# Cross-attention with a mixture of experts: the first batch's tokens are sent to their experts by indirect DMA, and GpSimd's arithmetic ahead of the loop moves

## The edit

The first batch's output projection is made in units 10 to 13, its normalisation, turning, logits and choice of expert in the last units. After the loop, each token's slot is worked out (expert times 128 plus its rank; spare rows for tokens past the capacity), four indirect DMAs send the rows to a DRAM buffer ordered by slots, the buffer is loaded back, turned and split, and each expert multiplies only its own 128 rows. The results go to DRAM, and four indirect DMAs fetch each token's row. The second batch is still multiplied with all experts. To make room, `probs` has four slots for six, and tiles are placed anew. Ahead of the loop, ScalarE and VectorE split the first weights, VectorE makes the low parts of the second half's context, and GpSimd's bias adds go into units 2 to 5.

```diff
-        P_SLOTS = 6
+        P_SLOTS = 4
...
+            sp.wait_ge(rows_sent, 16 * NTB)
+            sp.dma_start(rows[:, :, :], sent_rows[0:SPARE, :].rearrange("(e p) n -> p e n", p=PART)).then_inc(rows_loaded, 16)
+            sp.wait_ge(rows_made, E // 2)
+            sp.dma_start(made_rows.rearrange("(e p) n -> p e n", p=PART), made[:, :, :]).then_inc(rows_stored, 16)
...
@@ gpsimd @@
-            pool.wait_ge(wqk_loaded, 32)
-            nc.gpsimd.tensor_tensor(wqk_h[:, :, :, :], wqk_raw[:, :, :, :], one.unsqueeze(3).broadcast_to([PART, KT, 2, GW]),
-                                    ALU.mult).then_inc(wqk_high, 1)
...
+            pool.wait_ge(x_normed, 2)
             for g in range(TURNS):
                 low_turned(0, g)
             for half in range(HALVES):
                 add_swapped(0, half)
-            for g in range(CTX_TURNS):
-                low_turned(1, g)
             pool.wait_ge(x_normed, 2 * BATCH)
             pool.wait_ge(consts_loaded, 80)
-            for t in range(NT):
-                last = nc.gpsimd.tensor_tensor(x_sb[:, t, :], x_sb[:, t, :], bo_b[:, :], ALU.add)
-            last.then_inc(bias_added, 1)
             for w in range(1, UNITS):
                 for half in range(HALVES):
                     add_swapped(w, half)
+                if 2 <= w < 2 + NT // 2:
+                    for t in range(2 * (w - 2), 2 * (w - 2) + 2):
+                        last = nc.gpsimd.tensor_tensor(x_sb[:, t, :], x_sb[:, t, :], bo_b[:, :], ALU.add)
+                    last.then_inc(bias_added, 1)
...
+            pool.wait_ge(rows_zeroed, 16)
+            pool.wait_ge(slots_made, 1)
+            for t in range(NTB):
+                pool.indirect_dma_start(sent_rows, bass.IndirectOffsetOnAxis(ap=to_slot[:, t:t + 1], axis=0),
+                                        x_1n0[:, t, :], None).then_inc(rows_sent, 16)
+
+            pool.wait_ge(rows_stored, 16)
+            for t in range(NTB):
+                pool.indirect_dma_start(got[:, t, :], None, made_rows,
+                                        bass.IndirectOffsetOnAxis(ap=from_slot[:, t:t + 1], axis=0)).then_inc(rows_got, 16)
...
@@ vector, ahead of the loop @@
             x_stats(1)
+            low_qk_weights(0)
             ctx_stats(1)
+            low_v_weights(0)
             normalise_rows(1)
...
             stats_again(1)
+            low_ctx(0)
+            low_ctx(1)
             normalise_x_again(1)
+            low_ctx(2)
             low_k(0, 0)
+            low_ctx(3)
             low_k(0, 1)
...
@@ vector, after the loop @@
+            choose_slots()
+            for g in range(4):
+                low_W(g)
             invert_sums(LAST)
...
+            for g in range(4):
+                low_rows(g)
+            for t in range(NTB + 2, NT):
+                add_part(t)
+            x1_stats()
+            for ep in range(2):
+                make_rows(ep)
+            x1_normalise()
+            for ep in range(2, E // 2):
+                make_rows(ep)
+            low_x1T()
             choose(1)
+            weigh_tokens()
             add_experts(NTB)
+            add_experts(NTB + 1)
+            finish_first()
+            add_bias(NTB)
+            add_bias(NTB + 1)
+            add_experts(NTB + 2, with_bias=True)
+            add_experts(NTB + 3, with_bias=True)
...
@@ tensor @@
+            def wo_first(t):
+
+                pe.wait_ge(wo_loaded, 64)
                 pe.wait_ge(heads_normed, PAIRS)
+                pe.wait_ge(den_copied, FIRST_WO + t)
+                for r in range(PAIRS):
+                    last = nc.tensor.matmul(den_ps[:, 0:DIM], attn_T[:, r, t * PART:(t + 1) * PART], wo_pair(r),
+                                            start=(r == 0), stop=(r == PAIRS - 1))
+                last.then_inc(wo_first_done, 1)
...
+            def turn_sent(g):
+
+                k, h = divmod(g, 2)
+                pe.wait_ge(rows_loaded, 16)
+                pe.wait_ge(W_low, E)
+                for n in range(4):
+                    last = nc.tensor.transpose(psum[:, g, n * PART:(n + 1) * PART], rows[:, 4 * h + n, k * PART:(k + 1) * PART],
+                                               ident[:, :])
+                last.then_inc(rows_turned, 1)
+
+            def weigh_sent(ep):
+                pe.wait_ge(rows_low, 4)
+                for e in (2 * ep, 2 * ep + 1):
+                    cols = slice(e * CAP, (e + 1) * CAP)
+                    terms = [(a[:, k, cols], w_[:, k, e, :]) for k in range(KT) for a, w_ in
+                             ((rowsT_h, WT_h), (rowsT_h, WT_l), (rowsT_l, WT_h))]
+                    for n, (a, w_) in enumerate(terms):
+                        last = nc.tensor.matmul(psum[:, ep, e % 2 * DIM:(e % 2 + 1) * DIM], a, w_,
+                                                start=(n == 0), stop=(n == len(terms) - 1))
+                last.then_inc(rows_weighed, 1)
...
             sum_probs(LAST)
+            ranks(0)
+            for g in range(4):
                 turn_W(g)
             pe.wait_ge(o_copied, UNITS)
             pe.wait_ge(den_copied, UNITS)
             wo_part(NTB)
             wo_part(NTB + 1)
+            for g in range(4, E):
                 turn_W(g)
+            for g in range(4):
+                turn_sent(g)
+            wo_part(NTB + 2)
+            wo_part(NTB + 3)
             wo_last()
+            for ep in range(E // 2):
+                weigh_sent(ep)
+            turn_x1()
             gate_logits(1)
+            experts(NTB)
             ranks(1)
+            experts(NTB + 1)
+            turn_weights()
+            experts(NTB + 2)
+            experts_bias()
+            experts(NTB + 3)
```

More of the change, by code:

```diff
@@ L123, in xattn_moe_kernel @@
         rank_w = sb("rank_w", [PART, E])
+        shifted, expd, first, weight = [sb(name, [PART, NT, E]) for name in ("shifted", "expd", "first", "weight")]
+        zeros = sb("zeros", [PART, DIM])
+        slot0_of = sb("slot0_of", [PART, E])
+        spare_i = sb("spare_i", [PART, NTB], I32)
+        spare = sb("spare", [PART, NTB])
+        keep = sb("keep", [PART, NTB, E])
+        slot_e = sb("slot_e", [PART, NTB, E])
+        kept = sb("kept", [PART, NTB])
+        gate_kept = sb("gate_kept", [PART, NTB])
+        slot = sb("slot", [PART, NTB])
+        slot_any = sb("slot_any", [PART, NTB])
+        to_slot = sb("to_slot", [PART, NTB], I32)
+        from_slot = sb("from_slot", [PART, NTB], I32)
         logit = sb("logit", [PART, NT, E])
@@ L140, in xattn_moe_kernel @@
         WT_l = over("WT_l", [PART, KT, E, DIM], ctx_space + w_bytes, FP32R)
[L141 to L152, removed]
+        W_nat = over("W_nat", [PART, E * KT, DIM], raw_space)
+        late = [over(f"late_{n}", [PART, KT, BATCH * N], x_space + n * 4 * KT * BATCH * N) for n in range(2)]
+        x_1n0 = over("x_1n0", [PART, NTB, DIM], cos_space)
+        x_1T0 = over("x_1T0", [PART, KT, N], cos_space + 4 * S)
+        kb = 1024
+        x_1 = over("x_1", [PART, NTB, DIM], k_space)
+        x_1n = over("x_1n", [PART, NTB, DIM], k_space + 4 * kb)
+        x_1T = over("x_1T", [PART, KT, N], k_space + 8 * kb)
+        x_1Th = over("x_1Th", [PART, KT, N], k_space + 12 * kb, FP32R)
+        acc = over("acc", [PART, NT, DIM], k_space + 16 * kb)
+        rows = over("rows", [PART, E, DIM], k_space + 24 * kb)
+        rowsT_h = over("rowsT_h", [PART, KT, E * CAP], k_space + 32 * kb, FP32R)
+        rowsT_l = over("rowsT_l", [PART, KT, E * CAP], k_space + 40 * kb, FP32R)
+        made = over("made", [PART, E, DIM], k_space + 48 * kb)
+        got = over("got", [PART, NTB, DIM], k_space + 56 * kb)
+        x_1Tl = over("x_1Tl", [PART, KT, N], k_space + 60 * kb, FP32R)
+        acc_odd = over("acc_odd", [PART, 2, DIM], rot_space)
+        weight_T = over("weight_T", [E, N], rot_space + 4 * kb)
         psum = es.enter_context(nc.psum_tensor("psum", [PART, 8, BANK], FP32))
@@ L297, in _ @@
                     turn_sums(u - 1)
+                if u == PAIRS:
+                    sp.wait_ge(q_done, PAIRS)
+                    for h in range(2):
+                        for k in range(KT):
+                            r = 4 * h + 2 * k
+                            sp.dma_start(late[h][:, k, 0:N].rearrange("p (r n) -> p r n", n=DIM),
+                                         Wo_v[:, r:r + 2, :]).then_inc(wo_loaded, 16)
                 if w == LAST:
@@ L301, in _ @@
                     sp.wait_ge(k_done, HALVES * UNITS)
-                    sp.dma_start(wo_sb[:, :, :], Wo_v).then_inc(tail_loaded, 16)
+                    sp.wait_ge(v_done, V_PIECES * GROUPS)
                     sp.dma_start(W_nat[:, :, :], W_v).then_inc(W_loaded, 16)
+                    for h in range(2):
+                        sp.dma_start(late[h][:, :, N:2 * N],
+                                     b[4 * h:4 * h + 4, :].rearrange("(o k e) n -> o k (e n)", o=1, k=KT)
+                                     .broadcast_to([PART, KT, 2 * DIM])).then_inc(biases_loaded, 16)
```

(190 more changed lines are left out.)

247 lines of the change are left out of this document (116 added, 131 removed).

## The computation

```python
x = x + xattn(layernorm(x), ctx_1024, ...)      # x (2, 512, 256), ctx (2, 1024, 256)
x = x + moe(layernorm(x), wg, W, b)             # 8 experts of 256x256
# xattn: 16 heads of 64; q from x, k and v from ctx, rope on k
attn = softmax(clip((q @ k.T) / 8, -11, 11))
out = (attn @ v) @ Wo + bo
# moe: T = 2 * 512 tokens, so the capacity of an expert is C = T / 8 = 128
probs = softmax(xt @ wg); idx = argmax(probs)
locations = cumsum(one_hot(idx)) - one_hot(idx)
mask = one_hot(idx) * (locations < C)
gate = sum(probs * mask)
out = gate * (xt @ W[idx].T + b[idx])           # zero for tokens past the capacity
```

## Baseline

| what | before |
|---|---|
| median of 3 runs | 495.24 us (495.11 to 497.58) |
| profiled execution, its own time | 496.77 us |
| its span | 494.7 us |
| TensorE busy | 457.2 us, 92% |
| VectorE busy | 408.5 us, 83% |
| ScalarE busy | 238.7 us, 48% |
| GpSimd busy | 145.5 us, 29% |
| chain that ended last | TensorE 81%, VectorE 6%, GpSimd 3%, DMA 3% |

### Profiler output for the unedited kernel

How to read it: one execution, slowest core, us unless ns; L and a number is a source line. 1 busy time by engine, 2 the same in 40 slices (tenths; PEclk the granted TensorE clock), 3 DMA queues, 4 the chain that set the end, 5 groups by cost and what they waited for, 6 DMA issues and landing times.

```text
span 494.7 us, 7075 instructions
## 1 busy us (share of the span) xinstructions
PE 457.2 (92%) x2540; PEld 293.7 (59%) x2540; DVE 408.5 (83%) x678; ACT 238.7 (48%) x320; POOL 145.5 (29%) x174
## 2 busy tenths in 40 slices
PE   0367699999999999999999999999998999999997
PEld 0357456565555656555555656555554656988875
DVE  5988988888888888998888889888878665778876
ACT  1556645556555755555555655565554442612000
POOL 4668822240513223150522223151422200000000
PEclk9869599999999999999999999999999999999999
DMA  8814023221603242251415225140412810000011
GB/s 194 247 39 44 1 22 86 23 49 18 129 6 60 36 95 43 23 117 12 66 15 116 43 23 112 17 62 7 63 34 31 253 46 22 23 0 1 2 42 42
DMA packets 36274, 28.00 MB, mean 57 GB/s; under 512 B 16745, under 2 KB 30065, under 8 KB 36241
## 3 DMA queue, kind: packets, MB, share of 16 engines
q0 software_dynamic: 6320, 8.53, 15.3%
q1 hardware_dynamic: 29920, 19.03, 13.5%
HBM read 17.98 MB, written 1.11 MB: 39 GB/s over the span
## 4 chain that ended last, share of the span: by engine, by line
PE 81%; DVE 6%; POOL 3%; DMA 3%; SPq 2%; issue 2%; ACT 2%; DVEq 0%
PE psum L993 22%; PE psum L980 18%; PE psum L941 9%; PE psum L1124 9%; PE psum L964 7%; PE psum L922 5%; PE psum L1002 3%; DMA k_rot<-k_sin 3%; PE psum L1036 2%; PE psum L1029 1%; SPq L282 1%; POOL ctxT_l L343 1%; DVE probs L685 1%; DMA wqk_raw<-in_L_xattn_Wkv_dram 1%; DVE rs_b L572 1%
## 5 line engine op out<-in xcount | busy, mean ns | idle before, releaser
L350 POOL DMA_DIRECT2D k_rot<-k_sin x128 | 110.9, 1465 | 234.1 <-DVE k_rot L655 234.1
L467 ACT ACTIVATE probs<-psum 128x1024 f32<-128x1024 f32 x128 | 126.0, 1024 | 25.5 <-PE psum L980 25.5
L696 DVE TENSOR_TENSOR psum_acc<-psum_acc,probs 128x1024 f32<-128x1024 f32 x96 | 117.4, 1223 | 2.3
L993 PE MATMUL psum<-probs,v_sb 128*64 128x512 f32 x512 | 116.9, 598 | 0.0
L685 DVE TENSOR_SCALAR probs<-probs 128x1024 f32<-128x1024 f32 x128 | 87.6, 695 | 31.8 <-ACT probs L467 31.8
L993 PEld LDWEIGHTS psum<-probs,v_sb 128*64 128x64 f32 x512 | 33.9, 136 | 66.3 <-issue 60.6
L980 PE MATMUL psum<-q_hi,k_hi 64*128 64x512 f32 x256 | 58.3, 452 | 2.1 <-DVE k_lo L659 1.2
L980 PE MATMUL psum<-q_lo,k_hi 64*128 64x512 f32 x256 | 51.3, 397 | 0.0
L980 PE MATMUL psum<-q_hi,k_lo 64*128 64x512 f32 x256 | 51.3, 397 | 0.0
L980 PEld LDWEIGHTS psum<-q_hi,k_hi 64*128 64x128 f32 x256 | 24.4, 187 | 39.4 <-issue 30.5
L964 PE MATMUL psum<-wv_h,ctxT_h 128*128 128x256 f32 x128 | 36.5, 285 | 0.0
(11 more groups left out here) (139 smaller groups left out, 746.6 us busy)
## 6 DMA issues: line engine op xcount, KB each, us to landing
k_rot<-k_sin POOLq DMA_DIRECT2D x128, 64.0 KB, 3.6
rden_b<-rden_scratch SPq DMA_DIRECT2D x32, 128.0 KB, 3.1
attn_T<-in_ctx_dram SPq DMA_DIRECT2D x4, 512.0 KB, 6.7
wqk_raw<-in_L_xattn_Wq_dram SPq DMA_DIRECT2D x8, 256.0 KB, 3.4
wqk_raw<-in_L_xattn_Wkv_dram SPq DMA_DIRECT2D x8, 256.0 KB, 3.9
wv_raw<-in_L_xattn_Wkv_dram SPq DMA_DIRECT2D x8, 256.0 KB, 4.0
W_nat<-in_L_ffn_W_dram SPq DMA_DIRECT2D x1, 2048.0 KB, 13.0
x_sb<-in_x_dram SPq DMA_DIRECT2D x2, 512.0 KB, 5.0
```

Source lines behind the costliest of these rows:

```text
L350: pool.dma_start(k_rot[to, half, :], k_sin[of, half, :], accum_op=ALU.add).then_inc(k_swapped[half], 16)
L467: nc.scalar.activation(probs[:, c % P_SLOTS, :, :], scores[c % 2], ACT.Exp, scale=SCALE).then_inc(exp_done, 1)
L696: nc.vector.tensor_tensor(psum_acc[:, u % 2, :], prev, chunk(c), ALU.add).then_inc(summed, 1)
L993: last = nc.tensor.matmul(o_ps[head_rows(h), :], v_sb[:, u // 2 % 2, j, at + h * DHEAD:at + (h + 1) * DHEAD], probs[:, c % P_SLOTS, h, :], ...
```

## Expected

TensorE was taken to bound the kernel from the first unit to the last expert. 495 us less 5 ahead of the loop, less 17 of tail work, plus 17 of waits gave 490 us, range 480 to 499.

## Timing with the edit

Run time went up by 1.5%.

The changed kernel takes 503.48 us (median of 4 runs, 502.00 to 505.36) against 495.94 us before (now also a median of 4 runs): a ratio of 1.015 with a 95% interval of 1.0103 to 1.0196. It is slower, and outside the range that was given. Its profiled execution took 502.0 us, its span is 500.2 us.

What follows compares the result with a forecast made beforehand.

Steps and rivals of the forecast that it cites:

- The projection only moves to earlier units: In the loop: the first batch's output projection (7.10 us) was claimed only to move to earlier units, with no loss counted.
- The idle time of VectorE can absorb a later exp: In the loop: with four probability slots for six, VectorE's 1.27 us of idle time in a middle unit can absorb lateness.
- The tail, 17 us less work against 17 us of waits: After the loop: TensorE has 17 us less work, but waits on the new serial path and elsewhere eat the 17 us.
- The second batch's normalisation: In the tail: formerly hidden behind the first batch's experts, it was to leave about 6 us open.
- The wait behind the ranks: In the tail: the ranks behind the first expert tile were to leave 1 us open.
- The gain ahead of the loop: Ahead of the loop: moved weight splits and bias adds end stretched VectorE operations and start low parts sooner, 5 us (2 to 9).
- The strongest way to the other side: In the tail: indirect transfers cost twice direct ones and fetching made rows holds VectorE, about 501 us; slower overall had 0.24.

## Looking back

### Why the prediction was wrong

**What the change did as a whole.** It is two changes with opposite signs. The rearrangement ahead of the loop, alone, made the kernel 6.7 us faster (489.94 against 496.65 us). The dispatch by indirect DMA, with what was done to make room for it, then cost 13.5 us (503.48 against 489.94 us): 3.0 us by the four slots and some 10.5 us by itself (503.48 against 492.95 us). The main cause is that the work which the dispatch takes from TensorE came back as waits, and that the work which it moves to earlier units lost its use as cover. In the tail TensorE was busy 13.0 us less and idle 13.2 us more, so the tail took 76.4 us instead of 76.2 us and nothing was won there. In the loop, for which no difference was forecast, the kernel lost 14.1 us: the moved projection cost 14.1 us in its new units and freed only 3.9 us in the last one, and 3.5 us came in the units with GpSimd's bias adds. That outweighs the 8.8 us gained ahead of the loop. Two experiments filled the waits: with 6 us of ready work put into the wait for the sent rows the kernel took 497.16 us, 6.3 us less, so that wait held the end; and 7.1 us of repeated work put into the last unit cost nothing (502.19 us), so the place that the projection left there stood empty. No run puts the projection itself back into the last unit, so what that would give is not measured.

**"The projection only moves to earlier units": this step failed.** The forecast took it to cost nothing. The matmuls did move at their own price, 14.2 us in both places. But in the last unit, where no projections of a next unit are woven in, they had also covered the time that the keys' swap by DMA needs. Without them TensorE waited 5.61 us for the swapped keys instead of 0.73 us, and the scores behind the wait ran at a granted clock of 0.50: with a smaller wait ahead of it 7.3 us lost together. The forecast counted what the moved work costs and not what it hides. It also left out 3.0 us of turns and logits that moved from the tail into the last unit: its sum has them in neither place.

**"The idle time of VectorE can absorb a later exp" with four slots: it failed where a unit is disturbed.** The forecast put the two slots less at nothing, since VectorE had 1.27 us of idle time in a middle unit. In undisturbed units it held, 22.08 us before and after, although ScalarE then waits for the weighing 77 us in all. Where GpSimd's bias adds stretch VectorE's operations, the two slots less make TensorE wait: two units took 23.6 us instead of 22.1 us, and the kernel 3.0 us more, as the part ahead of the loop measured with six slots and with four (489.94 and 492.95 us).

**The tail, 17 us less work against 17 us of waits: right in the sum, by luck in its parts.** The way from the last sum to the loaded rows took 18.5 us, against 20 us assumed. TensorE's wait for the rows was 6.65 us, and the slow turns behind it cost some 1.8 us more, where 10 us had been put; a wait of 1.75 us for the last heads stood ahead of it. The second batch's normalisation, put at 6 us, left 0.82 us open, and the adds ahead of it 0.94 us. The wait behind the ranks, put at 1 us, was 1.58 us, and a second of 1.52 us stood ahead of the last tile; both end with a weighted sum of VectorE, and each has a slow expert tile behind it (7.32 and 7.36 us instead of 5.60 us). The work that went was 13.0 us and not 17 us: the 3.0 us left out of the sum went too, but slow stretches gave back nearly 6 us (1.8 us on the turns of the sent rows, 1.7 us on each of two expert tiles, 0.5 us on the second batch's turns). About 1 us stays unaccounted for.

**The gain ahead of the loop: right in kind, too small.** 5 us were forecast, 8.8 us came. The 128x4 operation that had stood for 4.37 us behind GpSimd's work took 0.16 us, and VectorE's eight normalising steps of the context 2.8 us together instead of 7.2 us. With this part of the change alone the gain was 6.8 us; where the other 2 us come from is not shown (in the profiles of the changed kernel and of its variants the first woven q projection starts between 56.0 and 57.5 us).

The strongest way to the other side, each indirect transfer at twice the price of a direct one and a fetch that holds VectorE, did not happen: each of the four sends took GpSimd 1.0 us, 1.3 us apart, the last landed 3.0 us after its start (the direct transfers of the key swap land after 3.4 us), and VectorE has no wait for the fetched rows in the trace. The kernel was slower with the indirect DMAs at the assumed price.

### What to carry to other kernels

When work is moved away from a place where TensorE never waits, ask which transfer it was hiding there; the profile before shows it as a landing time of several microseconds with almost no wait behind it (7.18 us and 0.73 us here). A serial path that saves work pays only if ready work that does not depend on it is queued inside its wait: here 6 us of ready matmuls stood behind the waiting turns, and putting them ahead gave 6.3 us. Slack that buffers give shows only in the units where something goes late, so judge it there and not in the steady ones.

### What the hardware showed that was not expected

Short waits of TensorE can cost more than their length. After 6.65 us without work the granted clock of the next 3.7 us was 0.52, close to the lower level of 1.2 GHz; after a wait of 1.58 us, with only some short matmuls ahead of it, it was 0.57 and cost 1.7 us more. With the place in the last unit filled, the matmuls there ran at full clock. But not every wait has this price: in the profile of the kernel with the last unit filled, the expert tile behind the same wait of 1.58 us ran at a granted clock of 1.00 and took 5.5 us, while the tile ahead of it, without a wait of its own, took 8.3 us at 0.65.

GpSimd's adds and VectorE slow each other. Timeline of GpSimd and VectorE in unit 3, changed kernel:

```profile
119.35 3.91 POOL L435 TENSOR_TENSOR x_sb<-x_sb,bo_b 128x256 f32<-128x256 f32 x2
119.91 1.64 DVE L786 TENSOR_TENSOR psum_acc<-probs 128x1024 f32<-128x1024 f32 x1
121.47 1.22 DVE L775 TENSOR_SCALAR probs<-probs 128x1024 f32<-128x1024 f32 x1
122.61 0.68 DVE L744 TENSOR_TENSOR k_sin<-psum,sinT 128x512 f32<-128x512 f32 x1
```

The eight 128x256 adds kept GpSimd busy 14.9 us in the loop, against 8.7 us ahead of the loop before. VectorE's clip (L775) beside them took 1.22 us instead of 0.69 us and its 128x1024 sum (L786) 1.64 to 1.9 us instead of 1.22 us, while its rope product (L744), which takes one operand from PSUM, kept 0.68 us. With the adds cut to one column, the same clip took 0.69 us again. The Trainium skill (SBUF — State Buffer, section "SBUF: two separate sides") says that the two engines share one port pair, that a VectorE operation takes it if it runs in a two-port mode or, against a GpSimd operation that reads SBUF, if it has two SBUF inputs, and that whichever comes second waits out the whole instruction of the other. The trace agrees as to which operations suffer: the sum has two SBUF inputs and was stretched, the rope product has one and was not. Whether the clip runs in a two-port mode, the trace does not show.
